# The causal mask of an attention kernel as a matmul into the scores instead of a multiply of the probabilities

### What does this kernel compute?

```python
scale = D_QK ** (-0.5)                       # D_QK = 128 + 64
...
attn = jnp.einsum('bhqd,bhkd->bhqk', query, key) * scale
causal = jnp.triu(jnp.ones((q_len, q_len), bool), k=1)      # q_len = 2048
attn = jnp.where(causal, -jnp.inf, attn)
attn = jax.nn.softmax(attn.astype(jnp.float32), axis=-1).astype(query.dtype)
out = jnp.einsum('bhqk,bhkd->bhqd', attn, v)
```

### What does the change do?

The table becomes -1e30 below the diagonal and 0 elsewhere. In a diagonal piece a third matmul, identity times table, adds it to the block's scores in PSUM between the two score matmuls, so that exp gives zero there. The multiplies on VectorE and their semaphore are gone, and attend waits for exp in every slot.

```diff
@@ pe_scores
             e.matmul(out=psA[:, bank + off:bank + off + wd], lhsT=KnT[hb][:, kt * 128:(kt + 1) * 128],
                      rhs=QnT[hb][:, q0:q0 + wd], start=(i == 0), stop=False)
+            if diag:
+                e.matmul(out=psA[:, bank + off:bank + off + 128], lhsT=ident[:], rhs=maskT[:],
+                         start=False, stop=False)
             mm = e.matmul(out=psA[:, bank + off:bank + off + wd],
                           lhsT=kpeT_aug[:, kt * 128:(kt + 1) * 128],
                           rhs=QpeT_aug[hb][:, q0:q0 + wd], start=False, stop=(i == len(pieces) - 1))
@@ pe_attend
-        if diag:
-            e.wait_ge(p_msk, NMASK * G + MASKS[s + 1])
-        else:
-            e.wait_ge(p_exp, n + 1)
+        e.wait_ge(p_exp, n + 1)
@@
-    def dve_mask(e, G, s):
-        n = NSL * G + s
-        diag = SLOTS[s][2]
-        e.wait_ge(p_exp, n + 1)
-        for off in diag:
-            po = 512 * (n % 4) + off
-            op = e.tensor_tensor(out=ptpool[:, po:po + 128], in0=ptpool[:, po:po + 128],
-                                 in1=maskT[:], op=ALU.mult)
-        op.then_inc(p_msk)
@@ dve_attention
-                if SLOTS[s][2]:
-                    dve_mask(e, G, s)
@@ _host_consts
-    tmaskv = np.triu(np.ones((128, 128), np.float64)).astype(ml_dtypes.bfloat16)
+    tmaskv = (NEG * np.tril(np.ones((128, 128), np.float64), -1)).astype(ml_dtypes.bfloat16)
```

More of the change, by code:

```diff
@@ L51 @@
 CHUNK_END = [max(s for s in range(NSL) if SLOTS[s][0] == qc) for qc in range(4)]
-MASKS = [sum(1 for t in SLOTS[:s] if t[2]) for s in range(NSL + 1)]
-NMASK = MASKS[NSL]
 VP = 130
@@ L283, in build_nc @@
     p_exp = sem("p_exp")
-    p_msk = sem("p_msk")
     av_mm = sem("av_mm")
```

### Where does the old version spend its time?

One profiled execution on the slowest core, in us unless ns is written; L12 is line 12 of the kernel. 1 busy time (PEld: TensorE's weight loads), 2 busy tenths in 40 slices (PEclk: granted clock), 3 DMA queues, 4 the chain that ended last, 5 costly groups with the idle time before them and its releaser, 6 DMA issues.

```text
span 4515.6 us, 64003 instructions; the slowest of 8 cores (4477.1 to 4515.6 us)
## 1 busy us (share of the span) xinstructions
PE 3517.2 (78%) x23008; PEld 1865.0 (41%) x23008; DVE 1176.7 (26%) x2523; ACT 1442.7 (32%) x2497; POOL 192.2 (4%) x294
## 2 busy tenths in 40 slices
PE   1566668999999937869935666689999999299699
PEld 0233334555555523434412323345555555144344
DVE  0222234333333311101102222353333333011011
ACT  0323311444444424530003232114444444145200
POOL 1000000000000000000010000000000000000000
PEclk9777788999999968989967777889999999699899
DMA  8766523566665554455560000111111110734544
GB/s 164 145 150 145 119 42 85 121 139 142 133 139 129 121 134 155 147 185 171 168 144 31 36 29 28 45 35 27 27 27 27 27 33 14 177 135 160 185 166 156
DMA packets 168287, 478.90 MB, mean 106 GB/s; under 512 B 87729, under 2 KB 91953, under 8 KB 130865
## 3 DMA queue, kind: packets, MB, share of 16 engines
q0 software_dynamic: 41760, 212.36, 23.6%
q1 hardware_dynamic: 110098, 195.33, 13.8%
q10 hardware_dynamic: 16128, 67.12, 3.7%
HBM read 418.53 MB, written 117.44 MB: 119 GB/s over the span
## 4 chain that ended last, share of the span: by engine, by line
PE 72%; ACT 9%; DMA 5%; issue 5%; another core or an unknown queue 4%; DVE 4%; SPq 1%; DVEq 0%; ACTq 0%; POOLq 0%
PE psA L351 9%; PE psB L453 7%; PE psB L544 6%; PE psA L518 5%; PE psA L642 5%; PE psB L642 5%; PE psB L670 5%; PE psA L520 5%; PE psA L670 4%; PE psA L392 4%; PE psB L351 3%; PE psB L462 3%; PE psB L435 3%; DMA xs<-x 2%
## 5 line engine op out<-in xcount | busy, mean ns | idle before, releaser
L784 ACT ACTIVATE ptpool<-psA 128x512 bf16<-128x512 f32 (+1 forms) x1152 | 657.2, 575 | 630.9 <-PE psA L520 622.4
L544 PE MATMUL psB<-Vh,ptpool 128*128 128x129 bf16 x4352 | 452.7, 225 | 78.9 <-DVE ptpool L1023 74.1
L351 PE MATMUL psA<-wa_bf,ln1T 128*128 128x512 bf16 x1536 | 469.7, 419 | 56.0 <-DVE ln1T L898 39.7
L518 PE MATMUL psA<-QnT,KnT 128*128 128x512 bf16 (+3 forms) x1280 | 462.2, 361 | 27.3 <-DMA QpeTa<-mT 17.4
L520 PE MATMUL psA<-QpeTa,kpeT_aug 65*128 65x512 bf16 (+3 forms) x1280 | 452.8, 364 | 0.0
L544 PEld LDWEIGHTS psB<-Vh,ptpool 128*128 128x128 bf16 x4352 | 319.9, 100 | 318.0 <-issue 167.9
L453 PE MATMUL psB<-qa_nT,wh 128*128 128x512 bf16 x1536 | 425.0, 378 | 1.0 <-ACT KnT L750 1.0
L642 PE MATMUL psA<-wo_bf,OT_wo 128*128 128x512 bf16 x1024 | 232.2, 389 | 176.8 <-DMA wo_bf<-wo 165.1
L332 PE MATMUL psB<-ident,ln_bf 128*128 128x128 bf16 x512 | 69.8, 303 | 298.2 <-ACT ln_bf L720 278.8
L670 PE MATMUL psA<-f_bf,ln2T 128*128 128x512 bf16 x1024 | 232.6, 388 | 41.0 <-DMA f_bf<-f_s 41.0
L723 ACT ACTIVATE ptpool<-psB 128x512 bf16<-128x512 f32 x32 | 19.1, 598 | 689.4 <-PE psB L351 689.4
(11 more groups left out here) (140 smaller groups left out, 4137.1 us busy)
## 6 DMA issues: line engine op xcount, KB each, us to landing
acc_f<-fac POOLq DMA_DIRECT2D x88, 1024.0 KB, 9.6
acc_g<-fac POOLq DMA_DIRECT2D x40, 1024.0 KB, 11.1
xs<-x SPq DMA_DIRECT2D x32, 1024.0 KB, 6.5
xre<-x SPq DMA_DIRECT2D x32, 1024.0 KB, 7.3
r_s<-r1sb ACTq DMA_DIRECT2D x32, 1024.0 KB, 4.1
r1f<-r_s SPq DMA_DIRECT2D x32, 1024.0 KB, 8.2
out<-outsb SPq DMA_DIRECT2D x32, 1024.0 KB, 4.8
wh<-whd POOLq DMA_DIRECT2D x32, 640.0 KB, 7.5
```

What stands on the lines that cost most here:

```text
L351: mm = e.matmul(out=dst[:, do:do + wd], lhsT=ln1T[:, kb * 128:(kb + 1) * 128], rhs=wa_bf[:, kb * 2112 + wof:kb * 2112 + wof + wd], start=( ...
L518: e.matmul(out=psA[:, bank + off:bank + off + wd], lhsT=KnT[hb][:, kt * 128:(kt + 1) * 128], rhs=QnT[hb][:, q0:q0 + wd], start=(i == 0), s ...
L544: mm = e.matmul(out=psB[:, ob:ob + 129], lhsT=ptpool[:, po:po + 128], rhs=Vh[hb][:, kt * VP:kt * VP + 129], start=(kt == 0 and tile % 2 == 0),
L784: e.activation(out=ptpool[:, 512 * (n % 4):512 * (n % 4) + wd], in_=psA[:, 512 * (n % 3):512 * (n % 3) + wd], func=AF.Exp).then_inc(p_exp)
```

### How fast was the old version?

| | us |
|---|---|
| median of 3 runs | 4521.78 |
| lowest of 3 runs | 4520.37 |
| the profiled execution's own time | 4517.19 |
| its span, slowest of 8 cores | 4515.6 |
| TensorE matmul busy in the span | 3517.2 (78%) |
| ScalarE busy | 1442.7 (32%) |
| VectorE busy | 1176.7 (26%) |

### Did it help?

Run time went down by 1.5%.

| | before | after |
|---|---|---|
| time of the profiled execution, us | 4517.19 | 4447.57 |
| span of its slowest core, us | 4515.6 | 4446.0 |
| TensorE busy, us (share) | 3517.2 (78%) | 3510.5 (79%) |
| VectorE busy, us (share) | 1176.7 (26%) | 1102.2 (25%) |
| median of all runs, us (4 each) | 4632.83 | 4588.03 |

The ratio after to before is 0.9845, 95% interval 0.9816 to 0.9874: 1.55% faster, about 70 us, and so within 2%. Some runs of every kernel were disturbed (one die at a lower clock); the medians hold them, the ratios leave them out.

A forecast was written before the change was run, and what follows sets the result against it. TensorE was taken to set the pace in attention. Added matmuls of 31 us less 62 us of waits won gave -31 us, from 4522 to about 4491 us, 8 times in 10 between 4460 and 4522 us.

The forecast's parts named there:

- The main cause, which was forecast: In attention, attend waits because the multiply stands in VectorE's order behind an eviction or normalise that itself waited for TensorE.
- The term for the removed waits: Attend's wait for the mask in attention, 74.1 us of TensorE's idle time; a sixth remains, 62 us won.
- the stated bound: TensorE's gaps ahead of attend bound the kernel's gain at about 43 us, half of 2%.
- The term for the added matmuls: In attention, 512 mask matmuls of 128 columns at 0.06 us each, 31 us, all on TensorE's path.
- The forecast's remainder: A sixth of attend's 74 us stays, at a chunk's first slot for the normalising before, and where exp is late.

### Why the forecast had the direction and missed the size

The forecast was 31 us less (4491 us, range 4460 to 4522), from 31 us added by the matmuls and 62 us won from attend's waits. Measured were about 70 us less.

**The main cause, which was forecast, holds.** Attend waited for the mask because of VectorE's program order, not for the length of the multiply. With the multiply kept and only moved one slot earlier in VectorE's program, ahead of the evictions and normalises of the slot before, the kernel took 4434.25 us, ratio 0.9809 (0.979 to 0.9828), and TensorE's wait for the multiply fell from 74.1 to 2.4 us. With the changed kernel's VectorE given 512 idle multiplies of the same size that nobody waits for, attention took 1625.7 us against 1618.6 without them (means of eight cores) and 1687.6 before. So neither the multiply's time nor VectorE's load mattered much: the place in its queue did, behind work that waits for TensorE itself. The change takes attend out of that circle.

**The term for the removed waits failed, and with it the stated bound.** The forecast took attend's listed 74.1 us of idle time as all that the stops cost, let 62 of it be won, and said that the gaps bound the gain at about 43 us. With the multiply removed and no matmul in its place the kernel was 97 us faster (4422.79 us against 4519.52). Two things were missing from the term.

First, a stop costs more than its listed gap. The listed idle time begins at the modelled end of the matmul before. That end lies 0.22 us after the start for 128 columns, while in a stream the next matmul starts after 0.06 us; so each stop costs some 0.16 us that stands as busy time. One stop, listed with 0.71 us, cost 0.87. Over all 184 stops of attend in the trace before, from each start to the next and less the usual distance, it was about 108 us against 78.9 listed; with the multiply removed and no matmul, about 16 against 9.5 in 43 stops. So attend's stops gave back some 92 us.

Second, the clock, which the forecast put at nothing. TensorE ran at 2.4 GHz with stretches at 1.2 GHz, where the same matmuls take about twice as long (12 of 128 columns: 1.28 us against 0.67). The removal took some 20 us from what these stretches cost.

This is the attention time of the runs in parts, an estimate from the start times in the traces: for each matmul the usual distance to the next start at 2.4 GHz, and what lay over it, ahead of attend, ahead of a score matmul, or at the lower clock (us, mean of the six cores of each trace whose records are complete; stops with a listed gap over 0.15 us).

| kernel | attention | usual distances | stops at attend | stops at scores | lower clock | rest |
|---|---|---|---|---|---|---|
| before | 1689.4 | 1470.0 | 105.3 | 27.1 | 69.8 | 17.2 |
| matmul alone added | 1701.0 | 1497.7 | 104.1 | 29.3 | 52.7 | 17.2 |
| after | 1620.1 | 1498.2 | 7.7 | 42.3 | 61.1 | 10.8 |
| before, multiply one slot earlier | 1597.5 | 1470.0 | 17.7 | 47.4 | 51.7 | 10.7 |
| multiply removed, no matmul | 1587.9 | 1470.0 | 14.3 | 46.3 | 48.5 | 8.8 |

TensorE's busy time fits this: without multiply and matmul it fell from 3517.2 to 3466.4 us with the same 23008 matmuls, by 50.8, while its idle time fell by only 49.0. About 22 us of the 50.8 had been hidden behind attend's stops, and about as much or a little more was the lower clock. Why the clock rose is open: it lost less time when the multiply went, when it was moved one slot earlier, and also when matmuls were added with the stops still there.

**The term for the added matmuls was about right, in part by luck.** The forecast had 512 x 0.06 = 31 us, read from two score matmuls of 128 columns that started 0.06 us apart. The usual distances give 28 us. Left out of the changed kernel, the matmuls gave 4422.79 us, ratio 0.9786 against 0.9845 with them: 27 us, by the intervals 11 to 43. Added alone to the kernel before, they cost about 17 us (4532.69 and 4536.64 us beside 4515.01 to 4519.78). Both are nets. With the stops there, 28 us of matmuls met 17 us less at the lower clock; in the changed kernel they met 13 us more at the lower clock and filled some 11 us of the waits that were left.

The Trainium skill, "Perfetto Trace Analysis", section "Tensor Engine Instruction (MATMUL, LD_WEIGHTS)", says that the end of a matmul in a profile is estimated and not observed. The Trainium skill, "TensorE: Matmul & The Clock Gate", section "Single matmul latency", gives a single warm matmul as (398 + N)/2.4 ns, by which an estimate for 128 columns is 219 ns. The trace's lengths agree (217/219/314 ns for the 512 mask matmuls: least, median, most), but their ends are modelled, so they are no measurement of it; the measured distance of the starts is 0.05 to 0.06 us.

**What the forecast did not have: a part came back as another wait.** The wait of the first score matmul of a head for its row of bounds rose from 17.4 us in 7 places to 39.0 us in 32. By the rows TensorE reaches the end of each head sooner, and this row, which goes from TensorE over ScalarE and VectorE and a DMA, does not come sooner by as much; no run changed that path alone. The forecast's remainder, a sixth of 74 us, was for waits of attend itself; there only 4.9 us of listed gaps are left.

The sum as it was measured: the removal -97 us (about -92 for attend's stops and -20 for the clock, and about +20 for the bound row, whose wait was 37.5 us there), the matmuls +27 us, together -70 us.

### What carries over to other kernels?

An idle gap of TensorE costs more than its row says: count from the start of the matmul before to the start of the next, less the distance that such a matmul has in a stream; with many short gaps the difference was nearly half of the gain here (about 29 us beside 70). When an engine waits for a short operation of another, look at what stands ahead of that operation in the other's program before you move the operation to a new engine: here, a move of one slot in the order gave 0.9809 and the matmul in its place 0.9845 (the intervals just overlap; attention alone took 1597.5 and 1620.1 us). When work is added to the engine that bounds the stage, take its distances in the stream (28 us here) and then look at the granted clock of the stage before and after: the whole time showed 27 us in one kernel and about 17 in another, and the clock had taken 13 us in the first and given back 17 in the second.

### What did the runs show of the hardware?

- A matmul of 128 columns with weights of its own, between two others with other weights, cost 0.05 to 0.06 us from start to start in the middle of a stream; its weight load (98 ns median) didn't show. The 512 of them add up to 28 us, 0.055 us each.
- A stop of TensorE cost about 0.16 us more than its listed gap: about 108 us for 184 stops listed with 78.9.
- The granted clock differed between kernels whose stops were the same: with 512 more matmuls, and attend's stops at 104.1 us beside 105.3, the stretches at 1.2 GHz cost attention 17 us less (52.7 beside 69.8, an estimate). What the clock answered to was not tested.
- Stages that no edit touched took between 2817.8 and 2842.8 us on the slowest cores of six traces, and 2796.0 to 2823.7 us on the eight cores of the trace before, so a difference of 20 us in the whole time, such as that of the idle multiplies, is read from the stage and not from the total.
